# Expert weights split during attention, routing two batches ahead, and the block table read once for each batch, in a fused four-layer kernel

## The edit

1. Each expert's W1 and W2 (256 KB each) is loaded into the staging buffer during the attention, one piece for every two pairs of heads, and GpSimd scales it, copies the high half and subtracts the low half there (three operations of 128x512 a piece, 16 pieces). The loads and the split at the start of the expert layer go. The split weights get SBUF of their own, partly over buffers that only the front layers use.
2. ScalarE norms the first rows ahead of the wait for the biases; the bias loads are issued first, the constants after them.
3. Routing of batch 1 is done before the first block; batches 2 and 3 are routed in the streams of batch 0 and 1. Scatters, transposing loads and side work are reordered to that, and the final norms move one batch later.
4. TensorE reads the block table of a batch, 23 entries, in one go ahead of its first block, where it read one entry ahead of each block.

```diff
-PE_AT = {"logits": 1, "ranks": 6}
-ACT_SIDE = {1: [("gelu", 0)], 3: [("tanh", 0)], 15: [("end0", 0)], 16: [("end0", 1)], 19: [("rows", 0)], 20: [("rows", 1)],
-            22: [("end1", 0)], 23: [("end1", 1)]}
-DVE_SIDE = {0: [("residual", 0)], 1: [("route", 0)], 2: [("route", 1)], 3: [("residual", 1)], 4: [("route", 2)],
-            5: [("residual", 2)], 6: [("residual", 3)], 7: [("route", 3)], 8: [("route", 4)], 9: [("route", 5)],
-            10: [("add", 0)], 11: [("add", 1)], 12: [("end", 0)], 13: [("end", 1)], 14: [("end", 2)],
-            15: [("residual", 4)], 16: [("residual", 5)], 17: [("end", 3)], 18: [("residual", 6), ("residual", 7)],
-            19: [("end", 4)], 20: [("end", 5)], 21: [("end", 6)], 22: [("residual", 8), ("final", 0)]}
+LOGITS_AT = {0: 7, 1: 1}
+RANKS_AT = {0: 12, 1: 5}
+ACT_SIDE = [
+    {0: [("rows", 2, 0)], 1: [("rows", 2, 1)], 9: [("gelu", 2, 0)], 10: [("tanh", 2, 0)], 16: [("rows", 3, 0)],
+     17: [("rows", 3, 1)]},
+    {2: [("gelu", 3, 0)], 3: [("tanh", 3, 0)]},
+    {0: [("end0", 0, 0)], 1: [("end0", 0, 1)], 7: [("end1", 0, 0)], 8: [("end1", 0, 1)], 21: [("end0", 1, 0)],
+     22: [("end0", 1, 1)]},
+    {4: [("end1", 1, 0)], 5: [("end1", 1, 1)], 18: [("end0", 2, 0)], 19: [("end0", 2, 1)]},
+]
+DVE_SIDE = [
+    {0: [("residual", 3, 0)], 1: [("residual", 3, 1)], 2: [("residual", 3, 2)], 3: [("residual", 2, 8)],
+     4: [("residual", 3, 3)], 5: [("residual", 3, 4)], 6: [("residual", 3, 5)], 7: [("residual", 3, 6)],
+     8: [("route", 2, 0)], 9: [("route", 2, 1)], 10: [("residual", 3, 7)], 11: [("route", 2, 2)], 13: [("route", 2, 3)],
+     14: [("route", 2, 4)], 15: [("route", 2, 5)], 19: [("residual", 3, 8)]},
+    {1: [("route", 3, 0)], 2: [("route", 3, 1)], 4: [("route", 3, 2)], 7: [("route", 3, 3)], 8: [("route", 3, 4)],
+     9: [("route", 3, 5)], 18: [("add", 0, 0)], 19: [("add", 0, 1)], 20: [("end", 0, 0)], 21: [("end", 0, 1)],
+     22: [("end", 0, 2)]},
+    {3: [("end", 0, 3)], 4: [("end", 0, 4)], 5: [("end", 0, 5)], 6: [("end", 0, 6)], 10: [("end", 0, 7)],
+     16: [("add", 1, 0)], 17: [("add", 1, 1)], 18: [("end", 1, 0)], 19: [("end", 1, 1)], 20: [("end", 1, 2)]},
+    {0: [("end", 1, 3)], 1: [("end", 1, 4)], 2: [("end", 1, 5)], 3: [("end", 1, 6)], 7: [("end", 1, 7)],
+     13: [("add", 2, 0)], 14: [("add", 2, 1)], 15: [("end", 2, 0)], 16: [("end", 2, 1)], 17: [("end", 2, 2)],
+     20: [("end", 2, 3)], 21: [("end", 2, 4)], 22: [("end", 2, 5)]},
+]
...
+        w1m = [sb(f"mo_w1_{h}", [P, NE * HID], F16) for h in "hl"]
...
+        front_memory = ctx.enter_context(ExitStack())
...
+        fw1 = [fr_sb(f"fw1_{h}", [P, HID], F16) for h in "hl"]
+        fw2 = [fr_sb(f"fw2_{h}", [P, NJ, C], F16) for h in "hl"]
+        tables = fr_sb("tables_s", [P, 6, P])
+        wk32 = fr_sb("wk32", [P, NH, D])
+        uw = fr_sb("uw", [P, NH, D])
+        front_memory.close()
+        w2m = [sb(f"mo_w2_{h}", [P, NE * HID], F16) for h in "hl"]
...
-        w32 = [sb(f"mo_w{i + 1}_32", [P, NE * HID]) for i in range(2)]
-        w1m = [sb(f"mo_w1_{h}", [P, NE * HID], F16) for h in "hl"]
-        w2m = [sb(f"mo_w2_{h}", [P, NE * HID], F16) for h in "hl"]
...
+                if a % 2 == 1 and a < NP:
+                    e, q = divmod(a // 2, 2)
+                    if e:
+                        sp.wait_ge(wt_split, 6 * e - 3 + 3 * q)
+                    else:
+                        sp.wait_ge(s_split, SPLITS * len(pieces))
+                    sp.dma_start(stage[:, q, :] if q == 0 else stage[:, q, :].rearrange("p (j c) -> p j c", c=C),
+                                 m_w1[e, :, :] if q == 0 else m_w2[e, :, :].rearrange("(j p) c -> p j c", p=P)
+                                 ).then_inc(wt_load[q].sem, 16)
...
-            with pool.Fori(0, NP // 2) as m:
-                for u in range(2):
-                    n = m * 2 + u
-                    _, p = pair_of(m, u)
-                    pool.wait_ge(at_full[w].sem, at_full[w].at(n, o))
-                    pool.sem_inc(passed, 1)
-                    pool.tensor_copy(wps[u][:, :], wp[:, bass.ds(p * C, C)]).then_inc(at_wp.sem, 1)
+            with pool.Fori(0, NE) as e:
+                for q in range(2):
+                    m = e * 2 + q
+                    w32 = stage[:, q, :]
+                    hi, lo = ((w1m, w2m)[q][n][:, bass.ds(e * HID, HID)] for n in range(2))
+                    step = Count(wt_split, 6, first=3 * q)
+                    for u in range(2):
+                        n = m * 2 + u
+                        _, p = pair_of(m, u)
+                        pool.wait_ge(at_full[w].sem, at_full[w].at(n, o))
+                        pool.sem_inc(passed, 1)
+                        pool.tensor_copy(wps[u][:, :], wp[:, bass.ds(p * C, C)]).then_inc(at_wp.sem, 1)
+                        if u == 0:
+                            pool.wait_ge(wt_load[q].sem, wt_load[q].at(e, 16))
+                            pool.sem_inc(passed, 1)
+                            pool.tensor_scalar(w32, w32, WS, None, ALU.mult).then_inc(wt_split, 1)
+                        else:
+                            pool.wait_ge(wt_split, step.at(e, 1))
+                            pool.sem_inc(passed, 1)
+                            pool.tensor_copy(hi, w32).then_inc(wt_split, 1)
+                            pool.wait_ge(wt_split, step.at(e, 2))
+                            pool.sem_inc(passed, 1)
+                            pool.tensor_tensor(lo, w32, hi, ALU.subtract).then_inc(wt_split, 1)
 
...
 
             logits(0)
             ranks(0)
+            logits(1)
+            ranks(1)
             for b in range(B):
                 pe.wait_ge(ro_table, b + 1)
                 if b == 0:
-                    pe.wait_ge(wt_lo, 2 * NCH)
-                held = []
+                    pe.wait_ge(wt_split, 3 * 2 * NE)
+                held = [pe.value_load(block_e[b][0:1, i:i + 1], min_val=0, max_val=NE - 1) for i in range(NB)]
                 for i in range(NB + LAG):
                     if i < NB:
-                        held.append(pe.value_load(block_e[b][0:1, i:i + 1], min_val=0, max_val=NE - 1))
                         hidden(b, i, held[i])
                     if i >= LAG:
                         outs(b, i - LAG, held[i - LAG])
-                    if b + 1 < B:
-                        if i == PE_AT["logits"]:
-                            logits(b + 1)
-                        if i == PE_AT["ranks"]:
-                            ranks(b + 1)
+                    if b + 2 < B:
+                        if i == LOGITS_AT[b]:
+                            logits(b + 2)
+                        if i == RANKS_AT[b]:
+                            ranks(b + 2)
...
-            act.wait_ge(wt_zero, 1)
+            rows(0, 0)
+            rows(0, 1)
             act.wait_ge(mc_load, 16 * N_MC)
             act.activation(bhl[:, :], b32[:, :], ACT.Copy, scale=WS).then_inc(wt_bias, 1)
-            rows(0, 0)
-            rows(0, 1)
-            for n in range(2 * NCH):
-                i, c = n % 2, n // 2
-                part = slice(c * CH, (c + 1) * CH)
-                act.wait_ge(wt_load, 16 * 2 * NCH)
-                act.activation((w1m, w2m)[i][0][:, part], w32[i][:, part], ACT.Copy, scale=WS).then_inc(wt_hi, 1)
-                if n == 3:
-                    tanh_gap(0)
-                    shared_gelu(0)
+            tanh_gap(0)
+            shared_gelu(0)
             rows(1, 0)
             rows(1, 1)
+            tanh_gap(1)
+            shared_gelu(1)
             for b in range(B):
                 for i in range(NB + 1):
                     n = b * NB + i
@@ -1188,21 +1228,21 @@
...
+                    for kind, of, part in ACT_SIDE[b].get(i, ()):
+                        if kind == "rows":
+                            rows(of, part)
+                        elif kind == "tanh":
+                            tanh_gap(of)
+                        elif kind == "gelu":
+                            shared_gelu(of)
+                        else:
+                            end_rows(of, 0 if kind == "end0" else 1, part)
                     ready = i - LAG - 1
                     if ready >= 0 and ready % 4 == 3:
                         rows_out(act, b, ready // 4)
                 rows_out(act, b, NG4 - 1)
+            end_rows(B - 2, 1, 0)
+            end_rows(B - 2, 1, 1)
             for k in range(2):
...
-            for part in range(9):
+            for part in range(8):
                 residual(0, part)
+            for part in range(3):
+                residual(1, part)
+            residual(0, 8)
             dve.wait_ge(wt_bias, 1)
             dve.scalar_tensor_tensor(bhl[32:32 + NE, :], b32[32:32 + NE, :], WS, bhl[32:32 + NE, :], ALU.mult,
                                      ALU.subtract).then_inc(wt_bias, 1)
+            for part in range(3, 7):
+                residual(1, part)
             for part in range(6):
                 route(0, part)
-            for part in range(9):
```

(98 more changed lines are left out.)

## What the kernel has to compute

```python
def _L1_ffn_ref(x, W1, b1, W2, b2, gate_W, shared_W, shared_b, gamma, beta):
    import jax, jax.numpy as jnp
    import numpy as np
    B, S, D, E, H, DO = (4, 256, 128, 8, 512, 128)
    TOP_K = 2
    LN_EPS = 1e-05
    d = x.shape[-1]
    flat = x.reshape(-1, d)
    n_exp = gate_W.shape[-1]
    probs = jax.nn.softmax(flat @ gate_W, axis=-1)
    topk_w, topk_idx = jax.lax.top_k(probs, TOP_K)
    topk_w = topk_w / topk_w.sum(axis=-1, keepdims=True)
    combine = (jax.nn.one_hot(topk_idx, n_exp, dtype=flat.dtype) * topk_w[..., None]).sum(axis=1)
    out = 0.5 * jax.nn.gelu(flat @ shared_W + shared_b, approximate=False)
    for e in range(n_exp):
        h = jax.nn.gelu(flat @ W1[e] + b1[e], approximate=False)
        out = out + combine[:, e:e + 1] * (h @ W2[e] + b2[e])
    mean = out.mean(axis=-1, keepdims=True)
...
x = x + _layernorm(_L0_attn_ref(_layernorm(x), guidance))
x = x + _layernorm(_L0_ffn_ref(_layernorm(x), W1, b1, W2, b2))
x = x + _layernorm(_L1_attn_ref(_layernorm(x), ...))
x = x + _layernorm(_L1_ffn_ref(_layernorm(x), ...))
```

## The kernel as it stood

| what | value |
|---|---|
| median of 3 runs (lowest to highest) | 1751.7 us (1751.61 to 1756.93) |
| profiled execution, its time / its span | 1751.85 us / 1750.0 us |
| last rows of the attention added | 1310.2 us from the start of the span |
| first block of batch 0 on TensorE | 1401.5 us |
| stretch 1401.5 to 1465 us | TensorE busy 52.4 of 63.5 us, VectorE 30.4, ScalarE 31.9 |
| stretch 1150 to 1200 us (attention) | TensorE busy 48.5 of 50 us, VectorE 43.1, ScalarE 32.7 |
| weight split on GpSimd, 1334.6 to 1375.5 us | 8 scalings (median 2.77 us) and 8 subtractions (median 2.12 us), of 128x1024 each |
| last block's hidden rows written | 1694.1 us |

### One profiled run, no edit

The page is one execution under the profiler, slowest core; times in us unless marked ns, Lnnn a source line. Parts: engine busy times, 40 slices in busy tenths (PEclk is TensorE's granted clock), DMA queues, the critical chain, the costliest instruction groups (busy, mean ns, idle before and its releaser), DMA issues.

```text
span 1750.0 us, 36589 instructions
## 1 busy us (share of the span) xinstructions
PE 1301.3 (74%) x11615; PEld 686.1 (39%) x11615; DVE 1256.6 (72%) x3063; ACT 900.1 (51%) x1486; POOL 219.5 (13%) x218
## 2 busy tenths in 40 slices
PE   2354373379999999999999999999981087868760
PEld 2243251234343434343434343434331065656650
DVE  5665856568888888888888888888876343645343
ACT  1234243246666666666666666666554044555541
POOL 5300000000000000000000000000004723634302
PEclk8586676679999999999999999999996598989995
DMA  5300000023121212121212121212114124133211
GB/s 169 152 1 1 1 0 1 1 50 51 25 50 25 49 25 49 25 49 25 49 25 49 25 49 25 50 25 49 25 31 114 46 52 92 57 84 84 66 39 45
DMA packets 213519, 80.05 MB, mean 46 GB/s; under 512 B 181666, under 2 KB 208308, under 8 KB 212804
## 3 DMA queue, kind: packets, MB, share of 16 engines
q1 hardware_dynamic: 197188, 64.68, 17.1%
q0 software_dynamic: 4096, 8.40, 1.6%
q10 hardware_dynamic: 12160, 6.03, 1.3%
HBM read 16.91 MB, written 18.35 MB: 20 GB/s over the span
## 4 chain that ended last, share of the span: by engine, by line
PE 59%; DVE 13%; ACT 10%; issue 10%; POOL 4%; SPq 2%; DMA 2%; ACTq 0%; DVEq 0%; POOLq 0%
PE sc L575 13%; PE av L606 13%; PE wk L542 4%; PE wk L582 4%; PE sc L1079 3%; ACT probs L724 2%; ACT psums L689 2%; PE av L1098 2%; PE wk L513 2%; PE av L1096 2%; PE sc L1082 2%; PE wk L514 1%; PE wk L515 1%; DVE bst L375 1%; DVE psums L834 1%
## 5 line engine op out<-in xcount | busy, mean ns | idle before, releaser
L606 PE MATMUL av<-probs,v_rows 128*64 128x512 f32 (+3 forms) x1536 | 330.9, 509 | 26.1 <-ACT probs L724 26.1
L724 ACT ACTIVATE probs<-sc 128x1024 f32<-128x1024 f32 (+3 forms) x384 | 305.7, 805 | 47.4 <-PE sc L575 42.1
L575 PE MATMUL sc<-opq,opk 64*128 64x512 f16 (+3 forms) x2310 | 256.0, 327 | 11.4 <-ACT v_rows L660 10.7
L854 DVE TENSOR_TENSOR psums<-psums,probs 128x1024 f32<-128x1024 f32 (+3 forms) x256 | 219.3, 857 | 12.1 <-DVE rst L404 6.5
L575 PEld LDWEIGHTS sc<-opq,opk 64*128 64x128 f16 x2310 | 79.1, 94 | 270.5 <-issue 160.3
L1379 DVE TENSOR_TENSOR mo_hidden_lo<-mo_hidden,mo_hidden_hi 128x512 f16<-128x512 f32 x92 | 63.8, 693 | 166.4 <-ACT mo_hidden_hi L1190 164.7
L1079 PE MATMUL sc<-mo_sorted,mo_w_h 128*128 128x128 f16 x368 | 85.8, 233 | 119.1 <-DMA mo_sorted<-sorted_rows 71.3
L965 POOL COPY wps<-wp 128x128 f32 x32 | 9.4, 293 | 1187.3 <-PE wk L542 893.4
L1186 ACT ACTIVATE mo_hidden<-sc 128x512 f32<-128x512 f32 x92 | 54.9, 596 | 151.4 <-PE sc L1082 150.7
L606 PEld LDWEIGHTS av<-probs,v_rows 128*64 128x64 f32 x1536 | 78.8, 135 | 123.6 <-issue 62.5
L575 PE MATMUL sc<-ramp_s,opb 64*128 64x512 f16 (+3 forms) x770 | 126.1, 324 | 0.0
(11 more groups left out here) (288 smaller groups left out, 3223.8 us busy)
## 6 DMA issues: line engine op xcount, KB each, us to landing
sorted_rows<-y SPq DMA_DIRECT2D x4, 1472.0 KB, 11.6
expert_rows<-mo_out_rows ACTq DMA_DIRECT2D x20, 256.0 KB, 2.6
mo_w<-in_L_ffn_W SPq DMA_DIRECT2D x8, 512.0 KB, 7.7
x<-in_L_attn_embeddings SPq DMA_DIRECT2D x4, 512.0 KB, 6.9
out<-x SPq DMA_DIRECT2D x4, 512.0 KB, 3.7
ramp_s<-const_ramp SPq DMA_DIRECT2D x1, 1152.0 KB, 6.2
opq<-rows SPq DMA_TRANSPOSE x66, 3.2
opk<-rows SPq DMA_TRANSPOSE x66, 3.2
```

The costliest lines, as they stand in the source:

```text
L575: last = pe.matmul(sc[s % 2][:, e * 512:e * 512 + cols], left[half, :], right[half, :], start=n_part == 0, stop=n_part == len(passes) - 1, ...
L606: last = pe.matmul(av[c][e * D:(e + 1) * D, off:HALF], v_rows[u][:, kt, e * D:(e + 1) * D], probs[s % NPROBS][:, e, 0:HALF - off], start=k ...
L724: act.activation(probs[s % NPROBS][:, :, 0:w], sc[s % 2][:, :].rearrange("p (e q) -> p e q", e=2)[:, :, 0:w], ACT.Exp).then_inc(at_exp.sem, 1)
L854: dve.tensor_tensor(total[:, :, off:HALF], base[:, :, off:HALF], p[:, :, 0:HALF - off], ALU.add).then_inc(at_sum.sem, 1)
```

## Forecast, written ahead of the run

Attention was taken as bound by TensorE, the expert layer by a chain through GpSimd to the first block, then TensorE with its gaps. 1751.7 - 25 - 15 - 19 + 4 = 1697 us, rounded down to 1694; range 1674 to 1714.

## On the chip

New time over old: 0.9745, so faster.

The kernel after takes 1709.86 us (median of 4 runs, 1707.0 to 1713.34); before, by the median of 4 runs, 1753.18 us. The ratio is 0.9745 (95% interval 0.9718 to 0.9771): 43 us faster. The forecast was 1694 us, 58 us faster.

The account below looks back on a forecast made before the run.

Parts of the forecast that it names:

- The start: Expert layer before the first block: scatter no longer behind the weight split, norm earlier, less about 3 us returned; net -25 us.
- the norm's gain: Start of the expert layer: the first rows' norm started 4.8 us after its factors; some 4 us more go.
- Between batches: Expert layer, waits for sorted rows outside the start, 16 us: loads issued a batch early remove them, -15 us.
- The table: Block table reads on TensorE: -40 us of idle between blocks, +21 us at three later batch starts; net -19 us.
- that term: Whole kernel: shorter stalls also keep the clock up, so the sum of 1697 us was rounded down to 1694.
- The attention: GpSimd gets 16 pieces, 56 us in all, holding up VectorE, which has 7 of 50 us free; +4 us.
- end: From the last block to the last store: claimed unchanged.

## Review

### Why the prediction was right in direction and range, and wrong on the table

The kernel takes 1709.9 us against 1753.2 before. The main cause of the gain is that 4 MB of weights are no longer loaded and split ahead of the first scatter: with the weights moved into the attention and nothing else changed, the kernel took 1723.1 us, 30.5 us less than before. Of the 31.5 us by which the first block came earlier, 24 are the scatter's wait behind GpSimd's split. Routing two batches ahead, with the new order of transfers, adds 20 to 24 us. Reading the block table in one go takes 8 to 10 us back: with a read ahead of each block again, and all other parts of the change kept, the kernel took 1699.5 us.

- **The start, forecast at 25 us less: right in the chain, short in one price.** The forecast said that the first scatter would follow the slots, the rows' places in the sorted order, at once, that the rows' norm would start with its factors, and that VectorE would be free of GpSimd. All three are in the trace: 24 us of waiting behind the split became 0.3 us, 4.8 us became 0.2, and the two 128x64 operations went from 3.16 to 0.36 us. With the weights moved alone, the first block came 60.0 us after the attention's last rows, 31.5 us earlier than before (91.5). In the whole change it came after 71.0 us, 20.5 us earlier: the 23 table reads ahead of it cost 10.7 us. The forecast charged about 3 for them and the ranks of batch 1 together. That the norm's gain would come from moving it ahead of the bias wait was wrong: with the weights gone and the old order kept, it also started at once.
- **Between batches, forecast at 15 us less: right.** The forecast said that the loads of sorted rows stood behind the turn, the transposing load of the batch after next. In the trace of before, batch 1's last scatter was issued at 1451.2 us and its load left at 1472.7, right behind that of batch 2. Two waits, 16 us together, are gone. The step from the weights alone to a kernel with routing ahead too took 18.0 us from the stretch of the blocks, 14.6 of them at these two boundaries.
- **The table, forecast at 19 us less: wrong, this is the step that failed.** The idle time of 0.58 us a block was seen rightly, and the blocks did become shorter, by 50 us in all (forecast 40). But a read was priced at 0.30 us, the length of the read instruction alone. Each read brings register operations and a check of the bounds (0.146 and 0.018 us) and the gaps between them: 23 took 15.8 us, 0.69 us each. The three later batch boundaries grew by 45 us, not 21. With all reads done twice, the time from the attention's end grew by 61.8 us for 92 reads, 0.67 us each. So the price of a read is that of the idle time which it was to remove, and moving reads from the blocks to the front of a batch moves the idle time and removes none. The Trainium skill, DMA: Bandwidth & Descriptors, "Latency and other measured facts", puts a floor of about 600 ns on a tensor_load. Here the measurement differs: a TENSOR_LOAD of one entry from SBUF has a minimum of 293 ns, and only with what goes with it does a read in a row reach 0.69 us.
- **Why one go is worse than neutral.** Ahead of the first block 10.7 us were exposed, though TensorE had been idle for 3.6 us before: the reads stood behind the ranks of batch 1, which came late. In the three later stalls the granted clock fell to 0.50, 1.2 GHz, and it was 0.52 to 0.59 in the 4 us after them; with a read ahead of each block it was 1.00 from the first blocks to the last. My estimate for that is 1.2 us a batch: the first five blocks behind a stall are 1.7 to 2.1 us shorter than with a read each, where later blocks gain 0.63 us each. The forecast took 3 us off because shorter stalls keep the clock up; the stalls became longer (15.8 us where waits of 7.5 and 8.6 us had been), so that term had the wrong sign. Behind the last block 3 us were lost against the kernel with a read for each block; there TensorE waited twice for VectorE's low halves, at most 1.8 us, while VectorE was at the final norm. That the faster blocks brought this about is my reading, which no run tests.
- **The attention, forecast at 4 us more: harmless, and for another reason than slack.** The forecast had GpSimd's work hold VectorE up, and VectorE's free time take up most of that. The attention lasts 936.7 us against 936.0. The split takes 52 us of GpSimd there (16 pieces of 1.49, 0.62 and 1.16 us), but VectorE then works on sums with an operand in PSUM and on a reduction, which took as long as without it (0.69 and 2.28 us each). With each subtraction done five times, 90 us more of GpSimd, it ran on into other operations of VectorE, two with both inputs in SBUF and a scaling with one, which grew by 15 us each. The attention grew by 82 us: TensorE was idle 48 us more, and its products took 34 us more at a granted clock of 0.96 in place of 1.00. VectorE's free time, 13% of the attention, did not absorb it. The Trainium skill, SBUF — State Buffer, "SBUF: two separate sides", has an exclusive lock for this: a VectorE operation in a 2-port perf mode, or one with two inputs in SBUF while GpSimd's reads SBUF, and a GpSimd operation block each other for a whole instruction. This case agrees for the operations with two inputs: the sum grew from 1.22 to 1.70 us in the mean, and the product with one input in PSUM stayed at 0.68 us. The scaling, with a single input, grew from 0.17 to 0.65 us; that it ran in such a mode no run here shows.
- **Sum.** From the attention's end: start -20.5, blocks -23.0, end +0.4, together -43.1 us, beside 43.3 in the medians. Forecast were -25, -34 and 0, and +4 for the attention. The shortfall of 15 us is less than the miss on the table: with its reads in the start, the table was forecast at about 16 us less, and it cost 8.3 us in the traces, 24 us worse. Without it the start gained 31.1 us (forecast 28), the blocks 17.8 (15), the end 2.5 (0), and the attention lost 0.7 (4), together 12 us better than forecast. That 1709.9 us lies within the range of 1674 to 1714 is partly luck: with the table's miss alone, 1694 + 24 = 1718 us, it would not.

### What to carry to other kernels

Price a short sequencer step by the distance from one such step to the next, not by the length of its one named instruction, and compare that with the gap it is to remove: if both are 0.6 to 0.7 us, grouping can only pay where the group lies in a wait that exists anyway; here 4.5 of the first 15.2 us did. Grouped idle time can cost more than spread idle time: here TensorE came out of each of the later stalls at half clock. When GpSimd work is laid beside VectorE, look at which operations VectorE has in that very stretch and where their operands lie; its share of free time did not tell the cost here.

### What the runs showed that I had not expected

- GpSimd's 52 us in the attention cost 0.7 us, and 90 us more cost 82: the same kind of work was free or almost fully paid, depending on which operations of VectorE it met. A short scaling with one input in SBUF was held as long as operations with two.
- The attention began between 367.2 and 378.1 us in six traces, though the layers ahead of it compute the same. In the kernel after, its 3.9 us later start than before came with slower products of the feed-forward layer at about 95 us (0.63 against 0.38 us). Differences under 10 us in a single trace of this kernel are better read from the attention's end on.
